# A graph network kernel: the rounded half also in PSUM, weights ahead, biases off TensorE

**Trace summary.** How to read it: one execution, slowest core, us unless ns; L and a number is a source line. 1 busy time by engine, 2 the same in 40 slices (tenths; PEclk the granted TensorE clock), 3 DMA queues, 4 the chain that set the end, 5 groups by cost and what they waited for, 6 DMA issues and landing times.

```text
span 3422.7 us, 56691 instructions
## 1 busy us (share of the span) xinstructions
PE 2963.3 (87%) x9569; PEld 1632.5 (48%) x9571; DVE 2063.4 (60%) x5753; ACT 1223.6 (36%) x1724; POOL 2431.0 (71%) x2366
## 2 busy tenths in 40 slices
PE   7377889998889979999898888988999988888887
PEld 6233444444555534455544444544555544444544
DVE  8333344447777746666666666654666666666676
ACT  0411112224455533333333444442333344344444
POOL 0277777777777657777777777756777777777774
PEclk9688999999999989999999999998999999999999
DMA  4777777777777667777777777767777777777775
GB/s 168 239 204 206 210 211 219 231 234 225 229 228 234 210 212 214 218 220 217 224 228 220 228 234 238 238 211 214 222 219 212 213 213 211 209 214 211 210 212 164
DMA packets 256857, 742.10 MB, mean 217 GB/s; under 512 B 44189, under 2 KB 45759, under 8 KB 256793
## 3 DMA queue, kind: packets, MB, share of 16 engines
q0 software_dynamic: 187680, 615.14, 61.8%
q10 hardware_dynamic: 57276, 105.62, 8.7%
q1 hardware_dynamic: 11868, 20.99, 1.8%
HBM read 688.67 MB, written 53.71 MB: 217 GB/s over the span
## 4 chain that ended last, share of the span: by engine, by line
PE 53%; issue 16%; DMA 11%; POOL 8%; DVE 4%; ACT 4%; DVEq 3%; ACTq 2%; POOLq 0%; SPq 0%
PE sum_ps L920 29%; PE root_ps L927 10%; PE prod_ps L927 9%; DMA raw<-table,idx_ring 9%; POOL raw L388 8%; ACT hi L784 2%; DVE raw L618 2%; DVE oh L591 1%; PE aggT_ps L900 1%; PE root_ps L935 1%; PE selfT_ps L942 1%; PE sum_ps L888 1%; DVEq L591 1%; DVEq L226 1%; DMA table<-stage 1%
## 5 line engine op out<-in xcount | busy, mean ns | idle before, releaser
L388 POOL DMA_INDIRECT raw<-table,idx_ring x2346 | 2415.4, 1030 | 867.4 <-issue 688.1
L618 DVE TENSOR_TENSOR raw<-raw,hi 128x344 fp32r<-128x344 f32 (+1 forms) x2358 | 1179.2, 506 | 1025.8 <-ACT hi L784 952.7
L784 ACT ACTIVATE hi<-raw 128x1024 fp32r<-128x1024 f32 x786 | 823.2, 1056 | 1432.1 <-SPq L311 1338.7
L920 PE MATMUL sum_ps<-raw,oh 128*128 128x512 f32 x3132 | 1230.0, 514 | 1.6 <-issue 1.5
L920 PE MATMUL sum_ps<-hi,oh 128*128 128x512 f32 x1572 | 609.3, 469 | 274.6 <-DVE raw L618 248.8
L591 DVE TENSOR_SCALAR oh<-iota_row,tile_base,dst_tab 128x128 fp32r<-128x128 bf16 x2358 | 782.9, 351 | 30.8 <-DMA table<-stage 29.7
L920 PEld LDWEIGHTS sum_ps<-raw,oh 128*128 128x128 f32 x3132 | 615.5, 198 | 359.2 <-issue 263.8
L927 PE MATMUL prod_ps<-W,aggT 128*128 128x512 f32 x1176 | 538.6, 601 | 22.9 <-ACT aggT L709 22.4
L920 PEld LDWEIGHTS sum_ps<-hi,oh 128*128 128x128 f32 x1572 | 272.1, 193 | 481.5 <-issue 459.3
L927 PE MATMUL root_ps<-W,selfT 128*128 128x512 f32 x800 | 408.0, 657 | 0.0
L927 PEld LDWEIGHTS prod_ps<-W,aggT 128*128 128x128 f32 x1176 | 218.3, 191 | 277.9 <-issue 266.4
(11 more groups left out here) (128 smaller groups left out, 1333.8 us busy)
## 6 DMA issues: line engine op xcount, KB each, us to landing
selfbuf<-table ACTq DMA_DIRECT2D x152, 256.0 KB, 3.8
raw<-table,idx_ring POOLq DMA_INDIRECT x2346, 3.8
table<-stage ACTq DMA_DIRECT2D x7, 1792.0 KB, 6.7
table<-X ACTq DMA_DIRECT2D x49, 256.0 KB, 4.0
table<-hbuf ACTq DMA_DIRECT2D x49, 256.0 KB, 3.8
X<-table ACTq DMA_DIRECT2D x49, 256.0 KB
X<-in_x SPq DMA_DIRECT2D x6, 2048.0 KB
out<-X ACTq DMA_DIRECT2D x48, 256.0 KB
```

Of the source, the lines that this page charges most:

```text
L388: nc.gpsimd.indirect_dma_start(out=raw[:, n, j, :], out_offset=None, in_=tables[L][:, :], in_offset=bass.IndirectOffsetOnAxis(ap=idx_ring[ ...
L618: return v.tensor_tensor(low, rows, high.bitcast(fp32), ALU.subtract)
L784: a.activation(rounded(n), raw[:, n, :, :], ACT.Copy).then_inc(S["hi_ready"], 1)
L920: last = mm(bank, of[:, j, :], half[:, j, :], start=fresh, stop=False, skip_group_check=True)
```

**Timings so far.**

| | before |
|---|---|
| median of three runs | 3422.34 us |
| profiled execution | 3424.49 us, span 3422.7 us |
| mean granted TensorE clock | 0.947 |
| PE busy | 2963.3 us, 87% |
| POOL busy | 2431.0 us, 71% |
| DVE busy | 2063.4 us, 60% |
| ACT busy | 1223.6 us, 36% |
| DMA | 742.10 MB, mean 217 GB/s |

**Computes.**

```python
def _gcn_conv(x, edge_index, W, b):
    ...
    norm = dinv[src] * dinv[dst]
    xw = x @ W
    msgs = norm[:, None] * xw[src]
    out = jax.ops.segment_sum(msgs, dst, num_segments=N)
    return out + b
...
def sage_conv(x, src, dst, Wl, Wr, b, num_nodes):
    msg = x[src]
    summed = jax.ops.segment_sum(msg, dst, num_segments=num_nodes)
    cnt = jax.ops.segment_sum(jnp.ones((src.shape[0],), dtype=x.dtype), dst, num_segments=num_nodes)
    mean = summed / jnp.maximum(cnt, 1.0)[:, None]
    return mean @ Wl.T + x @ Wr.T + b
...
x = _layernorm(x + _L0_gnn_ref(...))      # _gcn_conv(...) + t_emb @ Wt + bt
x = _layernorm(x + _L1_gnn_ref(...))      # sage_conv(relu(sage_conv(x)))
```

**Change tried.**

- ACT writes the rounded half a second time, into two banks of PSUM (`high_ps`), in two copies of 128x512 for each split group; DVE subtracts from there, in two operations of 512 columns for three of 336 to 344. `prod_ps` shrinks from three banks to one. ACT's second and third operation of a group wait for DVE's subtractions of the group before.
- `LEAD` goes from 2 to 1 and `FIN_LAG` from 3 to 2; in `groups` of ACT the own rows come ahead of the rounding.
- From block 29 of the first layer six of eight groups are split, no longer seven.
- The first layer's bias is added to `X` by DVE at the start and the second layer's in the copy of the own rows; their matmuls on PE go.
- `wr1t` is loaded at the start, `wr2t` after block 42 of the second layer.
- The zero rows of the tables are stored before `x` is loaded, from `zeros`; `dst_nat` and `dst_next` are loaded from `dst`, on two queues.
- The last tiles of a layer are finished, normed and stored in another order.

```diff
-    PIECES = ((0, 344), (344, 680), (680, CH * D))
...
-    FEW, MOST, NEARLY = (0, 4), (0, 1, 3, 4, 6, 7), (0, 1, 2, 3, 4, 5, 6)
-    SECTIONS = (((0, 29, FEW), (29, NBLK, NEARLY)), ((0, NBLK, MOST),), ((0, NBLK, MOST),))
+    FEW, MOST = (0, 4), (0, 1, 3, 4, 6, 7)
+    SECTIONS = (((0, 29, FEW), (29, NBLK, MOST)), ((0, NBLK, MOST),), ((0, NBLK, MOST),))
...
-    PR = 3
-    LEAD = 2
-    FIN_LAG = 3
+    LEAD = 1
+    PR = 1
+    FIN_LAG = 2
...
+        high_ps = pb("high_ps", [P, CH * D], fp32)
...
+    load_columns(sp, dst_nat, 0)
...
+            sp.wait_ge(S["consts_made"], 1)
+            for n in range(NL):
+                for j in range(2):
+                    sp.dma_start(tables[n][(T + j) * P:(T + j + 1) * P, :].rearrange("p (c e) -> p c e", e=P // 2),
+                                 zeros[:, :].bitcast(fp32).unsqueeze(1).to_broadcast([P, 2 * D // P, P // 2])
+                                 ).then_inc(S["zero_stored"], 16)
...
                 if L == 0:
+                    load_weights(0, w0, "wl_loaded")
+                    load_weights(1, wr1t, "wr_loaded")
+                elif L == 1:
+                    sp.wait_ge(S["prod_ready"], T * L + FIN_LAG)
+                    sp.wait_ge(S["x_stored"], 16 * T)
+                    load_weights(0, wl1t, "wl_loaded")
...
-            nc.gpsimd.memset(raw[:, :, :, :], 0.0).then_inc(S["zeroed"], 1)
-            pool.wait_ge(S["zero_stored"], 16 * NL)
+            pool.wait_ge(S["zero_stored"], 16 * 2 * NL)
...
+            for t in range(T):
+                if t % BT == 0:
+                    dve.wait_ge(S["staged"], t // BT + 1)
+                v.tensor_tensor(X[:, t, :], selfT_ps[:, :], X[:, t, :], ALU.add).then_inc(S["x_biased"], 1)
...
                     if L == 1:
-                        v.tensor_copy(tile_of_x(prev), root_ps[:, :]).then_inc(S["root_added"], 1)
+                        v.tensor_tensor(tile_of_x(prev), root_ps[:, :], b1_all[:, :],
+                                        ALU.add).then_inc(S["root_added"], 1)
...
-                def part(n, cols):
-
-                    rows, high, low = (of.rearrange("p c d -> p (c d)")[:, cols[0]:cols[1]]
-                                       for of in (raw[:, n, :, :], rounded(n), lo[:, n, :, :]))
-                    return v.tensor_tensor(low, rows, high.bitcast(fp32), ALU.subtract)
+                def low_part(n, j, splits):
+
+                    dve.wait_ge(S["high_shown"], splits * CH + (j + 1))
+                    return v.tensor_tensor(lo[:, n, j, :], raw[:, n, j, :], high_ps[:, j * D:(j + 1) * D],
+                                           ALU.subtract)
...
                         if n in split:
-                            k = split.index(n)
-                            dve.wait_ge(S["hi_ready"], (b - first_block) * len(split) + (hi_base + k + 1))
-                            part(n, PIECES[0])
+                            splits = (b - first_block) * len(split) + (hi_base + split.index(n))
+                            low_part(n, 0, splits).then_inc(S["low_made"], 1)
                             next(following)
-                            part(n, PIECES[1])
-                            next(following)
-                            part(n, PIECES[2]).then_inc(S["rows_ready"], 1 + unsplit_next)
+                            low_part(n, 1, splits).then_inc(S["rows_ready"], 1)
+                            last = next(following)
+                            if unsplit_next:
+                                last.then_inc(S["rows_ready"], 1)
...
+                def show_high(n, j):
+
+                    a.activation(high_ps[:, j * D:(j + 1) * D].bitcast(f32r), raw[:, n, j, :],
+                                 ACT.Copy).then_inc(S["high_shown"], 1)
...
                     for n in range(SLOTS):
+                        if L > 0 and n % HR == 0:
+                            each(act, rounds[n // HR], rounds[n // HR + 1], lambda r: own_rows(L, r), T + 1)
                         if n in split:
                             act.wait_ge(S["gathered"], b * SLOTS + (NG * L + n + 1))
                             a.activation(rounded(n), raw[:, n, :, :], ACT.Copy).then_inc(S["hi_ready"], 1)
-                        if L > 0 and n % HR == 0:
-                            each(act, rounds[n // HR], rounds[n // HR + 1], lambda r: own_rows(L, r), T + 1)
+
+                            splits = (b - first_block) * len(split) + (hi_base + split.index(n))
+                            act.wait_ge(S["low_made"], splits + 1)
+                            show_high(n, 0)
+                            act.wait_ge(S["rows_ready"], b * SLOTS + (NG * L + n + 1))
+                            show_high(n, 1)
                         each(act, ends[n], ends[n + 1], lambda t1: tile_end(L, t1))
...
-                if L == 0:
-                    mm(product(t1), ones[0:2, :].bitcast(f32r), brow[0:2, :], start=True, stop=False)
...
-                mm(root_ps[:, :], ones[0:2, :].bitcast(f32r), brow[0:2, :], start=True, stop=False)
-                by_weights(root_ps[:, :], selfT, 1, S["root_ready"], False)
+                if L == 2:
+                    mm(root_ps[:, :], ones[0:2, :].bitcast(f32r), brow[0:2, :], start=True, stop=False)
+                by_weights(root_ps[:, :], selfT, 1, S["root_ready"], L == 1)
...
-                        pe.wait_ge(S["rows_ready"], g + (NG * L + 1))
+                        pe.wait_ge(S["rows_ready"], g + (NG * L + 2))
```

More of the change, by code:

```diff
@@ L29, in gnn_resnorm @@
     NBLK = NG // SLOTS
-    FEW, MOST, NEARLY = (0, 4), (0, 1, 3, 4, 6, 7), (0, 1, 2, 3, 4, 5, 6)
-    SECTIONS = (((0, 29, FEW), (29, NBLK, NEARLY)), ((0, NBLK, MOST),), ((0, NBLK, MOST),))
-    HIS = len(NEARLY)
-    assert 2 not in MOST and 7 not in FEW + NEARLY
+    FEW, MOST = (0, 4), (0, 1, 3, 4, 6, 7)
+    SECTIONS = (((0, 29, FEW), (29, NBLK, MOST)), ((0, NBLK, MOST),), ((0, NBLK, MOST),))
+    HIS = len(MOST)
+    assert set(FEW) <= set(MOST)
     NC = NG * CH
@@ L46, in gnn_resnorm @@
     STORE_LAG = NORM_LAG + 1
+    assert STORE_LAG == FIN_LAG + 3
     ROOT_WINDOWS = 0.75 * NW
+    ROOTS_DONE = 42
+    assert ROOTS_DONE * SLOTS // HR > ROOT_WINDOWS + 2 * SLOTS // HR
     NL = 3
@@ L79, in gnn_resnorm @@
         brow = sb("brow", [P, D], f32r)
+        b1_all = sb("b1_all", [P, D], fp32)
         ones = sb("ones", [P, P], fp32)
@@ L120, in gnn_resnorm @@
         bin_row = sb("bin_row", [P, D], fp32, mid)
-        bias_hi = sb("bias_hi", [P, D], fp32, mid)
-        bias_lo = sb("bias_lo", [P, D], fp32, mid)
+        b1_row = sb("b1_row", [P, D], fp32, mid)
+        b2_row = sb("b2_row", [P, D], fp32, mid)
+        b2_hi = sb("b2_hi", [P, D], fp32, mid)
         cnt = sb("cnt", [P, T], fp32, mid)
@@ L169, in gnn_resnorm @@
         prod_ps = pb("prod_ps", [P, PR * D], fp32)
+        high_ps = pb("high_ps", [P, CH * D], fp32)
         root_ps = pb("root_ps", [P, D], fp32)
         hist_ps = root_ps
-        tmp_ps = [prod_ps[:, n * D:(n + 1) * D] for n in range(PR)] + [sum_ps[:, 0:D]]
+        tmp_ps = [prod_ps[:, 0:D], high_ps[:, 0:D], high_ps[:, D:2 * D], sum_ps[:, 0:D]]
         names = """edges_copied pad_made dst_loaded x_loaded consts_made oh_ready oh_used hist_done deg_made
-            total_ps rows_loaded rows_cast src_ps dst_ps tabs_made loads_done bias_ps bias_made ended_made
-            staged stage_stored0 stage_stored1 zero_stored w_loaded chain rows_ready zeroed gathered hi_ready
+            total_ps rows_loaded rows_cast src_ps dst_ps tabs_made loads_done bias_ps b0_made b0_all_ps b1_all_ps bias_made x_biased ended_made
+            staged stage_stored0 stage_stored1 zero_stored wl_loaded wr_loaded chain rows_ready gathered hi_ready
             pe_done self_loaded sum_ready agg_ready aggT_done aggT_ready prod_ready prod_read next_made next_used
@@ L179, in gnn_resnorm @@
             mean_ready squares_made rstd_ready norm_ready x_stored h_stored h_ready x_reloaded idx_copied
-            out_stored ended_ps slot_claimed x_tail_zero""".split()
+            out_stored ended_ps slot_claimed x_tail_zero high_shown low_made""".split()
         names += """order_read order_ps order_known sort_loaded sort_consts sort_oh_made sort_ranked sort_placed
@@ L199, in product @@
         def product(t1):
-            return prod_ps[:, bass.ds((t1 % PR) * D, D)]
+            return prod_ps[:, :]
         def sums_of(L, t1, cols=D):
@@ L207, in rounded @@
         def rounded(n):
-            return hi[:, n if n < HIS else 2, :, :]
+            return hi[:, MOST.index(n), :, :]
         def sections(L):
@@ L239, in each, with load_columns @@
                 eng.nop()
+        def load_columns(eng, buf, skip):
+            for p0, p1 in ((0, P // 16 * 14), (P // 16 * 14, P - 1)):
+                eng.dma_start(buf[p0:p1, :], dst[p0 * EC + skip:p1 * EC + skip].rearrange("(p c) -> p c", c=EC)
+                              ).then_inc(S["dst_loaded"], 16)
+            left = E - (P - 1) * EC - skip
```

(95 more changed lines are left out.)

**Predicted.** POOL was taken to set the pace, PE close behind. Gather relief of 35, 35 and 10 us, 25 from biases and 5 each at the start and two layer changes sum to 120, less 10 for handshakes: 3312 us, range 3240 to 3420.

**Effect.** The edit cost 0.74% of the run time.

The changed kernel takes 3451.18 us (median of ten runs, 3445.2 to 3455.09), the kernel before 3423.88 us in the ten runs beside them (3419.52 to 3433.85). The ratio is 1.0074, 95% interval 1.0062 to 1.0086: it is slower by 0.7%, about 25 us.

The account below looks back on a forecast made before the run.

Parts of the forecast that it names:

- the strongest way to a slower time: With the lead gone PE waits for ACT and DVE after each of 147 tile ends, 1 us each; 3460 us, slower 0.14.
- the PSUM part: Subtraction with one operand in PSUM relieves POOL's gathers: 35 us each in layers two and three, 10 in the first.
- the small parts: Bias matmuls removed, net of unsplit groups, 25 us; zero rows, earlier loads and weights ahead, perhaps 5 at start and each layer change.
- The faster gathers: In the second layer, 1.035 us per gather against an estimated 0.943 undisturbed; 70 us lost to the subtraction there.
- POOL set the pace: Second layer, 1220 to 2260 us: POOL taken for about 1015 of 1040 us, PE close behind, busy for 936.
- new handshakes: A deduction of 10 us from the summed gain of 120 us.
- 70 to 75% busy: ACT's load in the second layer with two PSUM copies per split group, some 345 us per layer added to 402 of 1040.
- the biases net of the unsplit groups: Bias matmuls leave PE for two layers, about 50 us; twenty more unsplit groups give 17 back; 25 of net 33 counted.

**Why the prediction was wrong.**

Forecast were 3312 us and a gain of 3%; measured were 3451 us, 0.7% slower than before.

**The main cause of the loss is `LEAD` 1.** The sum that led to 3312 us had no term for it. ACT handled a tile's end two groups after the group that ends the tile, and now one. Its queue runs in order, so where it stops for PE's sum it also stops rounding the rows that come next, and DVE and then PE run dry at the next delay. In two such places of the traces that was the start of a block, where ACT stands for 1.7 us: PE then stood for 3.31 us in the changed kernel and for 2.98 us in the kernel before with `LEAD` 1. Three pairs of runs that differ in this constant alone show the cause: the changed kernel takes 3451 us with 1 and 3406 with 2; the changed kernel with the old subtraction 3467 and 3398; the kernel before 3502 and 3426. By the ratios to the kernel before that is 45, 71 and 75 us, and each alone exceeds the 25 us by which the change lost.

The lost lead was foreseen only as the strongest way to a slower time, put at 3460 us, with 0.14 for any slower time. That 3460 came near 3451 is in part luck. It counted a wait of 1 us and more at each of 147 tile ends; 45 to 75 us are 0.3 to 0.5 us each. It looked for more at own rows, where the changed kernel has 19 long gaps of PE for 16 before, while those ahead of split groups went from 5 to 31. And it joined to this gathers that stay slow, and they did not.

**`LEAD` 1 alone doesn't explain the distance to 3312 us.** The changed kernel with `LEAD` 2 takes 3406 us, still some 90 us above the forecast. Of the 135 us between the forecast (110 less than before) and the result (25 more), 45 are the lead, 82 are the PSUM part, the copies and the subtraction from there (forecast as 80 gained for 10 of handshakes, measured as 12 lost), and 8 the small parts. Counted in the other order, the lead first, it is 71 for the lead and 56 for the PSUM part.

**How the loss comes about.** With `LEAD` 1 in the kernel before, ACT's wait for the sums rose from 282 to 705 us and PE's gaps of 2.5 us and more from 21 to 49 in two layers. Of 78 us between the profiled runs, 29.5 are more idleness of PE and 48.8 slower matmuls at the same count. In the changed kernel, too, 33 of the 46 us between the profiled runs with `LEAD` 1 and 2 are slower matmuls. The clock after such a gap: in the changed kernel PE idled for 3.31 us up to 2165.84 us, and the granted clock from 2166 to 2168 us is 0.50, that is 1.2 GHz for 2.4 (start and end, length, busy us of PE, PEld, DVE, ACT and POOL, clock, DMA share, GB/s):

```profile
2166.00:2168.00 2.00, 2.00 (x6) 1.29 (x7) 2.00 (x6) 0.67 (x2) 1.39 (x3) 0.50 0.69 205
2170.00:2172.00 2.00, 2.00 (x5) 0.76 (x4) 0.00 (x0) 1.22 (x2) 0.00 (x0) 0.88 0.76 249
```

A granted clock of 0.947 over 3422.7 us stands for 2 x 0.053 x 3422.7 = 363 us at 1.2 GHz, and 0.936 over 3501.0 for 448 us: 85 us more at the lower level, which cost half of that, 43 us, an estimate beside the 48.8 us measured. It is a rough one: the mean clock of one kernel differs from run to run (0.944 to 0.955 in seven runs of the kernel before, 0.934 to 0.943 in the four with `LEAD` 1), and in the changed kernel a run with 0.938 took 3445.2 us and one with 0.946 took 3447.5. The Trainium skill, "TensorE: Matmul & The Clock Gate", section "HAM oscillation — how this bites in real kernels", describes matmuls that start at half rate after an idle wait of PE; the windows above agree. It can't be told from these runs which of the gaps brought the clock down, since gaps of 2 us were sometimes followed by the lower level too.

**The faster gathers: right in kind, but POOL was the pace only before.** The prediction was that a subtraction with one operand in PSUM would take a gather from 1.03 to about 0.94 us and bring 80 us. It took it to 0.952 us. With the copies made in both kernels and only the operand's place changed, the gather went from 1031 to 951 ns and the time down by 114 us. But the prediction also had POOL set the pace, and with faster gathers it no longer did: at `LEAD` 2 its gathers took 183 us less than in the kernel before, and its waits for PE to give back slots rose from 133 to 322 us. Whether the 114 us come by the rate of issue or by rows that land sooner wasn't separated. The Trainium skill, "GPSIMD Engine Reference", section "8. Key points", says that GpSimd shares its SBUF interfaces with VectorE and contends with its instructions that have two SBUF inputs; this pair of runs agrees.

**The price of the copies: the term that was mis-sized.** The prediction took 10 us off for "new handshakes" and nothing for the copies themselves: ACT, at 70 to 75% busy, seemed to have room. The share was near (686 of 1040 us, 66%, in the second layer), and the conclusion was wrong. Made but not read, at `LEAD` 2, the copies with their waits cost 126 us against the kernel without them. Average room isn't room where it counts: PE waited 115 us in all for ACT's copy of a tile's transposed sum, 32 us in the kernel without copies. PE's idleness grew by 38 us between these two profiled runs, and its 9474 matmuls, the same in both, took 76 us longer. How the 126 us split into ACT's work, the handshakes and the subtraction in two pieces for three stays open. Cost and relief nearly cancel: with `LEAD` 2 the whole PSUM part makes the kernel 12 us slower, with `LEAD` 1 14 us faster.

**The small parts: about right.** The prediction had 5 us at the start, 10 at the layer changes and 25 from the biases net of the unsplit groups, 40 in all. The first gather came 8.6 us earlier, POOL stood 2.8 and 4.2 us less at the two layer changes, and the whole change without its PSUM part and with `LEAD` 2 was worth 32 us. How the biases, the single product bank and the order of the last tiles share in it wasn't measured.

**The steps by ratios to the kernel before:** the small parts take 32 us away, the copies add 126, reading them takes 114 away, and `LEAD` 1 adds 45, 25 us in all. These are four differences along one row of kernels, so they must add up to the measured loss; the sum doesn't test them, and in another order the single figures differ (71 for the lead, as said).

**What to carry to other kernels.**

Where one in-order engine both prepares the work of the groups to come and serves the end of the groups behind, the number of groups between the two is a resource: price a step of it in a run of its own, in idleness and in clock, before it is given away for a gain elsewhere; here it was 45 to 75 us. Work moved to an engine that is busy for 36% of the time can still cost, here 126 us, where other engines wait for that engine's other duties; look at who waits for it, not only at its share. And where a change holds several parts, putting one constant back can find the part that hides a loss, but one cause found doesn't explain the whole distance to the forecast: add up the rest too.

**What the runs showed of the hardware.**

- An indirect DMA of 128 rows took POOL 1030 to 1040 ns beside subtractions of two SBUF tiles, in five kernels, and 951 to 952 ns beside subtractions of an SBUF and a PSUM tile, in two, with the time of the subtraction itself all but unchanged (688 and 681 ns for 512 columns). Two of these kernels differ in that operand's place alone (1031 and 951 ns).
- A change that left PE's instructions as they were (9569 matmuls) made it 48.8 us busier, with a granted clock of 0.936 for 0.947 in the profiled runs. It came with 28 more gaps of 2.5 us and more in two layers.
- The mean granted clock of one kernel differed from run to run without the time following it: 0.938 at 3445.2 us and 0.946 at 3447.5 and 3450.8 us in the changed kernel.
